# Group norm's scale and shift folded into centred copies of the output projection, with small operands built on chip

### What does this kernel compute?

```python
x = x + retention(layernorm(x), ctx)      # L0_xattn
x = x + experts(layernorm(x))             # L0_ffn: gate, top 6 of 16, SwiGLU, shared expert
x = x + gamma * channel_attention(layernorm(x), ctx)   # L1_xattn
x = x + quantised_swiglu(layernorm(x))    # L1_ffn

def retention(x, ctx):
    Q, K, V = x_h @ Wh, ctx_h @ Wh, ctx_h @ Wh          # per head h
    scores = Q @ K.T / sqrt(128)
    A = maximum(abs((scores * decay).sum(over batches)), 1)
    O = A @ V
    Y = (O - mean(O)) / sqrt(var(O) + 0.001) * gn_gamma + gn_beta
    return (relu(x @ wg_w) * Y) @ wo_w
```

### What does the change do?

Wo is loaded as before and two copies of it are made on chip, one with its rows scaled by gn_gamma and one by gn_beta. From every row its own mean is taken, and a further column (number 257) holds minus that mean, so that the product of any row of tokens with such a copy comes out with its mean over the 256 outputs already removed and with minus the mean beside it. The gate relu(x @ wg) is transposed and multiplied with the beta copy; the product (O - mean) * gate is transposed, a half at a time, and multiplied with the gamma copy; the group norm's inverse deviation multiplies that result behind the projection. The residual is kept in the same form: centred rows and minus their mean (xne). Statistics of the new rows are taken from the centred rows, after these are there.

The transposed Wh, the identity, the core's own rows of ctx (transposed) and their transposes are no longer loaded but built: the context's columns are ordered so that each core's own positions come first, and TensorE, GpSimd and ScalarE copy or transpose them. The load order, the number of fillers, the unit after which w1n's rows are reduced (12 to 15 instead of 11 to 14) and the order of a few pieces of ScalarE's and GpSimd's work change as well. w1n moves behind the fourth part of down_w.

```diff
 WARM_COPY = 2
-WARM_CTX = 5
-WARM_GN = 6
-WARM_LN = 6
+WARM_CTX = 3
+WARM_GN = 1
+WARM_LN = 2
...
 
 
-C_ID = 0
-C_FOLD = C_ID + P
+C_FOLD = 0
 C_DEC = C_FOLD + R
 C_GAM = C_DEC + H1 * ST * R
...
         wyt_done = sem("wyt_done")
-        wyt_copied = sem("wyt_copied")
+        wyt_copied = [sem(f"wyt_copied{c}") for c in range(KD)]
         proj_done = sem("proj_done")
...
+        WRT_PS, BETA_PS, KEYS_PS = bank[4][:, 0:D], bank[5][:, 0:D + 1], bank[5][:, 0:D]
+        WYT_PS, PROJ_PS = [bank[4][:, 0:P], bank[7][:, 0:P]], bank[0][:, 0:D + 1]
+        LAST_V_PS = bank[1][:, 0:ST * HD]
...
-        ROWS_AT = [11, 12, 13, 14]
+        ROWS_AT = [12, 13, 14, 15]
...
             sp.dma_start(xres[:], x).then_inc(x_in, 16)
-            sp.dma_start(wht_s, wh_t).then_inc(wht_in, 16)
+            sp.dma_start(wh_s, wh).then_inc(wh_in, 16)
+            sp.dma_start(ctxt[:, 0, :], ctx_t[0:P, :]).then_inc(ctxt_in[0], 16)
+            sp.dma_start(ctxt[:, 1, :], ctx_t[P:2 * P, :]).then_inc(ctxt_in[1], 16)
             sp.dma_start(cst[:], consts).then_inc(cst_in, 16)
-            sp.dma_start(ctxt[:, 0, :], ctx_t[0:P, :]).then_inc(ctxt_in[0], 16)
-            sp.dma_start(wh_s, wh).then_inc(wh_in, 16)
-            sp.dma_start(ctxt[:, 1, :], ctx_t[P:2 * P, :]).then_inc(ctxt_in[1], 16)
+            sp.dma_start(wo_s, wo).then_inc(wo_in, 16)
             sp.dma_start(wg_s, wg).then_inc(wg_in, 16)
...
             up_weights(0)
-            sp.dma_start(gn_s, gn).then_inc(gn_in, 16)
-            sp.dma_start(wo_s, wo).then_inc(wo_in, 16)
...
                 up_weights(k)
+            down_weights(3)
             sp.dma_start(w1n[:], w1).then_inc(w1_in, 16)
-            down_weights(3)
             down_weights(4)
-            sp.dma_start(keys[:], ctx_own).then_inc(keys_in, 16)
-            sp.dma_start(vals_t[:], ctx_own_t).then_inc(vals_in, 16)
             sp.dma_start(w2n[:], w2).then_inc(w2_in, 16)
...
+            link(nc.gpsimd.memset(ident, 1.0))
+            nc.gpsimd.affine_select(ident, ident, [[-1, P]], ALU.is_equal, 0.0, base=0, channel_multiplier=1).then_inc(ident_ready, 1)
...
             inverse_deviation()
+
+            for c in range(KD):
+                pool.wait_ge(ctxt_in[c], 16)
+                nc.gpsimd.tensor_copy(ctx_own[:, c, :].rearrange("p (b r) -> p b r", b=B),
+                                      ctxt[:, c, :].rearrange("p (b t) -> p b t", b=B)[:, :, 0:R]).then_inc(own_ready, 1)
+            pool.wait_ge(cst_in, 16)
+            pool.wait_ge(own_ready, KD)
+            nc.gpsimd.tensor_scalar(vals_t[:], ctx_own, gam3, 0.0, ALU.mult, ALU.add).then_inc(vals_scaled, 1)
+
+            pool.wait_ge(wo_mean, 2)
+            for dst, scale in ((wob, gn_beta), (wog, gn_gamma)):
+                for c in range(KD):
+                    nc.gpsimd.tensor_scalar(dst[:, c, 0:D], wo_s[:, c, :], scale[:, c:c + 1], dst[:, c, D:D + 1],
+                                            ALU.mult, ALU.add).then_inc(wo_scaled, 1)
             low_weights(0)
-
-            pool.wait_ge(w_relu, 1)
-            pool.wait_ge(gn_in, 16)
-            nc.gpsimd.tensor_tensor(wgam[:], wrel[:], gn_s[:, 0, :], ALU.mult).then_inc(w_scaled, 1)
-            nc.gpsimd.tensor_tensor(wbet[:], wrel[:], gn_s[:, 1, :], ALU.mult).then_inc(w_scaled, 1)
+            low_weights(1)
             inverse_deviation()
-            for k in range(1, 4):
+            low_weights(2)
+            inverse_deviation()
+            for k in range(3, UNITS):
                 low_weights(k)
-            inverse_deviation()
-            for k in range(4, UNITS):
-                low_weights(k)
-
-            pool.wait_ge(vals_in, 16)
-            nc.gpsimd.tensor_scalar(vals_t[:], vals_t[:], gam3, 0.0, ALU.mult, ALU.add).then_inc(vals_scaled, 1)
 
...
             statistics(0, xres[:])
             centred(0, xres[:]).then_inc(xn1_ready, 1)
...
+            dve.wait_ge(wo_in, 16)
+            link(nc.vector.tensor_reduce(wsum_o[:], wo_s, AX.X, ALU.add))
+            dve.wait_ge(cst_in, 16)
+            for dst, scale in ((wob, gn_beta), (wog, gn_gamma)):
+                nc.vector.scalar_tensor_tensor(out=dst[:, :, D], in0=wsum_o[:], scalar=-1.0 / D, in1=scale,
+                                               op0=ALU.mult, op1=ALU.mult).then_inc(wo_mean, 1)
+
             dve.wait_ge(folded, 1)
             link(nc.vector.tensor_tensor(AT_PS, AT_PS, cst[:, C_DEC:C_GAM], ALU.mult))
             link(nc.vector.tensor_scalar(floored[:], AT_PS, 1.0, None, ALU.max))
             nc.vector.scalar_tensor_tensor(out=attn[:].rearrange("p g s -> p (g s)"), in0=AT_PS, scalar=-1.0, in1=floored[:],
                                            op0=ALU.mult, op1=ALU.max).then_inc(attn_ready, 1)
-            dve.wait_ge(v_done, 4)
-            nc.vector.tensor_copy(val[:, 1, 2:4, :, :].rearrange("p b s e -> p (b s e)"), V_PS[1][1][:]).then_inc(v_copied[1], 1)
+            dve.wait_ge(v_done, 7)
+            nc.vector.tensor_copy(val[:, 1, 2, :, :].rearrange("p s e -> p (s e)"), V_PS[1][1][:, 0:ST * HD]).then_inc(v_copied[1], 1)
 
             dve.wait_ge(o_done, 1)
             statistics(1, O_PS)
-            dve.wait_ge(w_scaled, 2)
-            link(nc.vector.scalar_tensor_tensor(out=GATED_PS, in0=O_PS, scalar=mv[:, 1, 0:1], in1=wgam[:],
-                                                op0=ALU.subtract, op1=ALU.mult))
+            dve.wait_ge(w_relu, 1)
+            for c in range(KD):
+                cols = slice(c * P, (c + 1) * P)
+                nc.vector.scalar_tensor_tensor(out=wy[:, cols], in0=O_PS[:, cols], scalar=mv[:, 1, 0:1], in1=wrel[:, cols],
+                                               op0=ALU.subtract, op1=ALU.mult).then_inc(wy_ready, 1)
+            dve.wait_ge(wyt_done, 2)
+            nc.vector.tensor_copy(wyt[:, 1, :], WYT_PS[1]).then_inc(wyt_copied[1], 1)
+
+            dve.wait_ge(beta_done, 1)
+            dve.wait_ge(xn1_ready, 2)
+            link(nc.vector.tensor_tensor(shift2[:], BETA_PS, xne[:], ALU.add))
+            dve.wait_ge(proj_done, 1)
             dve.wait_ge(rstd_ready, 2)
-            nc.vector.scalar_tensor_tensor(out=wy[:], in0=GATED_PS, scalar=rstd[:, 1:2], in1=wbet[:],
-                                           op0=ALU.mult, op1=ALU.add).then_inc(wy_ready, 1)
-            dve.wait_ge(wyt_done, 1)
-            nc.vector.tensor_copy(wyt[:, 1, :], WYT_PS[1]).then_inc(wyt_copied, 1)
-            dve.wait_ge(proj_done, 1)
-
-
-            statistics(2, PROJ_PS)
-            centred(2, PROJ_PS).then_inc(xn2_ready, 1)
-            nc.vector.tensor_copy(xres[:], PROJ_PS).then_inc(x2_copied, 1)
+            nc.vector.scalar_tensor_tensor(out=xne[:], in0=PROJ_PS, scalar=rstd[:, 1:2], in1=shift2[:],
+                                           op0=ALU.mult, op1=ALU.add).then_inc(xn2_ready, 1)
+            dve.wait_ge(xn2_ready, 1)
+
+
+            statistics(2, xn)
             dve.wait_ge(x2_hi, 1)
             nc.vector.tensor_tensor(xt_lo[:].rearrange("p c q -> p (c q)"), XT_PS, xt_hi[:].rearrange("p c q -> p (c q)").bitcast(F32),
                                     ALU.subtract).then_inc(x2_lo, 1)
+            nc.vector.tensor_scalar(xres[:], xn, xne[:, D:D + 1], None, ALU.subtract).then_inc(x2_copied, 1)
 
             def gate_top():
                 dve.wait_ge(gu_done, 1)
@@ -608,7 +648,7 @@
                 nc.vector.reciprocal(sw_inv[:, a:b], sw_top[:, a:b]).then_inc(inverses_ready, 1)
 
             extra = {s: [lambda i=i: weight_rows(PIECES[i][2])] for i, s in enumerate(ROWS_AT)}
...
-            SCALE_AT = {13: range(0, 1), 14: range(1, 3), 15: range(3, 5), 16: range(5, 6)}
+            SCALE_AT = {14: range(0, 1), 15: range(1, 3), 16: range(3, 5), 17: range(5, 6)}
 
             act.wait_ge(consts_ready, 1)
             nc.scalar.activation(table[:], table[:], ACT.Exp)
+            act.wait_ge(wht_turned, 1)
+            nc.scalar.copy(wht_s, WHT_PS.rearrange("p (h e) -> p h e", h=H1)).then_inc(wht_copied, 1)
...
@@ -775,7 +817,7 @@
             nc.scalar.activation(sco[:, 0, :], SC_PS[0], ACT.Copy, scale=rstd[:, 0:1]).then_inc(scores_copied, 1)
 
             def values_copy(h, pair):
-                act.wait_ge(v_done, 2 * h + pair + 1)
+                act.wait_ge(v_done, 4 * h + 2 * pair + 2)
                 nc.scalar.copy(val[:, h, 2 * pair:2 * pair + 2, :, :].rearrange("p b s e -> p (b s e)"),
                                V_PS[h][pair][:]).then_inc(v_copied[h], 1)
 
...
-            for k in range(1, 3):
-                high_weights(k)
+            act.wait_ge(v_done, 8)
+            nc.scalar.copy(val[:, 1, 3, :, :].rearrange("p s e -> p (s e)"), LAST_V_PS).then_inc(v_copied[1], 1)
+            act.wait_ge(wrt_turned, 1)
+            nc.scalar.copy(wrt, WRT_PS.rearrange("p (h q) -> p h q", h=H1)).then_inc(wrt_copied, 1)
+            high_weights(1)
             act.wait_ge(wyt_done, 1)
-            nc.scalar.copy(wyt[:, 0, :], WYT_PS[0]).then_inc(wyt_copied, 1)
-            high_weights(3)
```

(148 more changed lines are left out.)

### What did one profiled run look like?

One profiled execution on the slowest core, in us unless ns is written; L12 is line 12 of the kernel. 1 busy time (PEld: TensorE's weight loads), 2 busy tenths in 40 slices (PEclk: granted clock), 3 DMA queues, 4 the chain that ended last, 5 costly groups with the idle time before them and its releaser, 6 DMA issues.

```text
span 82.4 us, 1399 instructions; the slowest of 8 cores (80.7 to 82.5 us)
## 1 busy us (share of the span) xinstructions
PE 73.3 (89%) x471; PEld 55.2 (67%) x471; DVE 41.5 (50%) x120; ACT 44.0 (53%) x97; POOL 45.6 (55%) x61
## 2 busy tenths in 40 slices
PE   4959999996979999999999979999996979999750
PEld 1154769962529999999999959986953738354430
DVE  1402002535163754733335399946969928398540
ACT  6001115571727999755556109763889898540200
POOL 3130000399999999999999971570386604232020
PEclk9999999999999999999999999999999999999996
DMA  1798999999999999999999972000000064000001
GB/s 29 117 232 255 334 271 321 328 291 327 288 342 326 308 330 344 293 317 399 346 274 322 271 310 118 11 0 8 0 0 0 3 245 168 0 0 0 8 0 64
DMA packets 5505, 15.66 MB, mean 190 GB/s; under 512 B 621, under 2 KB 1530, under 8 KB 5370
## 3 DMA queue, kind: packets, MB, share of 16 engines
q1 hardware_dynamic: 5498, 15.57, 60.2%
HBM read 15.43 MB, written 0.14 MB: 189 GB/s over the span
## 4 chain that ended last, share of the span: by engine, by line
PE 41%; DMA 28%; POOL 14%; DVE 8%; ACT 3%; issue 2%; SPq 1%; DVEq 0%
DMA down_w<-moe_down_dram 23%; POOL up_lo L439 10%; PE bank L862 6%; PE bank L982 5%; PE bank L995 5%; PE bank L895 5%; DMA arena<-wh_t_dram 5%; PE bank L960 4%; DVE arena L693 3%; ACT arena L823 2%; PE bank L1045 2%; PE bank L869 1%; PE bank L1109 1%; POOL rstd L432 1%; PE bank L1074 1%
## 5 line engine op out<-in xcount | busy, mean ns | idle before, releaser
L439 POOL TENSOR_TENSOR up_lo<-up_raw,up_hi 128x704 fp32r<-128x704 f32 (+1 forms) x18 | 29.9, 1691 | 10.8 <-ACT up_hi L731 10.8
L862 PE MATMUL bank<-zeros_b 128*128 128x512 bf16 x61 | 17.9, 422 | 1.2 <-DVE zeros_b L520 1.2
L982 PE MATMUL bank<-down_w,hid_t 128*128 128x256 f32 x50 | 13.6, 383 | 0.6 <-DMA down_w<-moe_down_dram 0.5
L731 ACT CAST up_hi<-up_raw 128x704 fp32r<-128x704 f32 (+1 forms) x18 | 13.8, 783 | 0.0
L960 PE MATMUL bank<-up_hi,xt_hi 128*128 128x352 f32 (+1 forms) x36 | 11.0, 386 | 0.5 <-ACT xt_hi L795 0.5
L806 ACT ACTIVATE sg<-bank,rstd 128x176 f32<-128x176 f32 x18 | 7.3, 412 | 7.1 <-PE bank L960 7.0
L589 DVE COPY hid_t<-bank 128x128 f32<-128x128 f32 (+1 forms) x18 | 6.1, 339 | 9.5 <-PE bank L972 9.3
L862 PEld LDWEIGHTS bank<-zeros_b 128*128 128x128 bf16 x61 | 6.5, 107 | 6.5 <-issue 1.3
L982 PEld LDWEIGHTS bank<-down_w,hid_t 128*128 128x128 f32 x50 | 8.3, 190 | 1.8 <-DVE hid_t L589 1.2
L960 PE MATMUL bank<-up_hi,xt_lo 128*128 128x352 f32 (+1 forms) x36 | 8.7, 324 | 0.0
L960 PE MATMUL bank<-up_lo,xt_hi 128*128 128x352 f32 (+1 forms) x36 | 8.7, 324 | 0.0
(11 more groups left out here) (157 smaller groups left out, 109.3 us busy)
## 6 DMA issues: line engine op xcount, KB each, us to landing
up_raw<-moe_up_dram SPq DMA_DIRECT2D x17, 352.0 KB, 13.6
down_w<-moe_down_dram SPq DMA_DIRECT2D x5, 640.0 KB, 17.7
w1n<-w_dram SPq DMA_DIRECT2D x1, 1408.0 KB, 17.3
arena<-ctx_t_dram SPq DMA_DIRECT2D x2, 512.0 KB, 6.7
sw_b<-sw_dram SPq DMA_DIRECT2D x1, 832.0 KB, 4.4
w2n<-w_dram SPq DMA_DIRECT2D x1, 704.0 KB, 19.6
up_raw<-moe_first_dram SPq DMA_DIRECT2D x1, 368.0 KB, 9.5
arena<-wg_dram SPq DMA_DIRECT2D x1, 256.0 KB, 7.5
```

Source lines behind the costliest of these rows:

```text
L439: nc.gpsimd.tensor_tensor(up_lo[:, k % WBUFS, 0:w], up_raw[:, k % RAWS, 0:w], up_hi[:, k % WBUFS, 0:w].bitcast(F32), ALU.subtract).then_in ...
L731: nc.scalar.copy(up_hi[:, k % WBUFS, 0:w], up_raw[:, k % RAWS, 0:w]).then_inc(w_hi, 1)
L862: mm(bank[b][:], zeros_b[:, 0:P], zeros_b[:], start=True, stop=True)
L982: last = mm(ACC, hid_t[:, e % HTS, o:o + P], down_w[:, j, :], start=False, stop=j == CH - 1)
```

### How fast was the old version?

| | |
|---|---|
| median of 3 runs | 84.84 us (83.69 to 84.96) |
| the profiled execution's own time | 84.29 us |
| its span on the slowest core, core 4 (others 80.7 to 82.4) | 82.5 us |
| granted clock, all cores | 0.989 to 1.0 |
| busy share of the span: PE, PEld | 89%, 67% |
| DVE, ACT, POOL | 50%, 53%, 55% |
| q1's packets, share of 16 DMA engines | 60.2% |
| HBM read | 15.43 MB |

### Faster or slower?

Faster: a run takes 0.62% less time than it did.

The changed kernel takes 83.62 us (median of 20 runs, 82.86 to 85.05) against 84.14 us of the kernel before (20 runs, among them the three known ahead, whose median was 84.84). The ratio is 0.9938, with an interval of [0.9912, 0.9963]: about 0.6% faster, where 3% was forecast. A second comparison, against other runs of the kernel before, gave 0.9935. Ratios leave out runs in which one die ran slower or that lie over 1.5% above the kernel's fastest; medians and ranges of times are of all runs.

The account below looks back on a forecast made before the run. An engine-by-engine attention chain, then expert units fed by saturated DMA queues, bound the kernel. Experts start 2.5 us earlier and end at about 55.1 against 57.7; tail unchanged: 84.84 - 2.5 gives about 82.3 us, range 80.8 to 83.7.

Parts of the forecast that it names:

- the last term: Expert units after TensorE's wait for VectorE ends at about 47.7 us: 7.4 us of work remain, ending at about 55.1.
- the way to no gain: w1n lands 1.5 us later than reckoned, or VectorE's reductions stretch the last units: 84.3 us; within 2% had chance 0.25.
- The three changes of the chain: Group norm: GpSimd product wait (0.39), second deviation pass and wait (0.48 + 0.41), statistics ahead of centring (0.68) go.
- 2.0 us removed: Attention chain behind the group norm: waits, second pass and statistics go, near 2.0 us; one pass of 0.48 stays.
- 0.44 added: Ahead of the attention output: transposes of the gate add 0.44 us.
- 0.7 returned: Attention chain: smaller and earlier context loads and fewer filler matmuls return about 0.7 us.
- 640 KB more ahead of it, about 450 KB less: DMA queue before w1n: more down_w, less of other loads; at 313 GB/s w1n lands near 46.3 us, against 45.79.
- the wait for down_w: Experts: TensorE's 1.51 us wait for a part of down_w queued behind w1n is removed by loading that part first.
- both waits: Experts before the change: TensorE stops 0.53 us through w1n's landing at 45.79, then 1.51 us for down_w.
- The extra work on ScalarE and GpSimd: An extra ScalarE copy and late cast of weights may cost 1 us early, inside the wait for w1n.

Follow-up runs that it names:

- second profile of the changed kernel: The changed kernel run again unaltered, beside the kernel before with new order and w1n in pieces but without the fold; ratio 0.9935 to the kernel before (10 runs).

### Why was the prediction wrong?

The main cause of the small gain is the landing of w1n, one load of 1408 KB that VectorE reduces in between the expert units. In the changed kernel the experts end 9.43 us after that landing on every core but the one whose clock fell, whatever their start, and the landing did not come earlier: in the profiled executions the first reduction began at 45.4 us before and 45.9 us after (medians of the cores), while the experts' start moved from 23.7 to 20.7. The proof is the changed kernel with the same load issued in four pieces, each waited for by itself: 0.963 of the time before (interval 0.952 to 0.974), where the change as it stands has 0.994 (0.991 to 0.996). The same cut of the load, made in the kernel before with only its load order changed, takes that from 1.018 to 0.981.

The prediction did see that the end hangs on this landing. Its sum was: w1n lands at 46.3 us, TensorE starts again at 47.7, 7.4 us of expert work remain, end at 55.1 instead of 57.7. Measured on the slowest core: 46.73, 48.05, 9.0 and 57.05. Point by point:

- The step that failed is the last term, the 7.4 us of work left behind the wait. It was taken from the kernel before, where TensorE needs 7.26 or 7.27 us from the same place to the end of the experts, on all eight cores; with w1n in pieces it needs the same. Behind a late w1n it needs 8.11 or 8.12 us on seven cores, and 9.00 on the slowest. Here are the first and the last row of this stretch: core 4 of the kernel before, then core 0 of the changed kernel, with a mean clock of 1.000, then core 1 with w1n in pieces:

```profile
50.43 0.38 PE L972 MATMUL bank<-cst,hid 128*128 128x128 f32 x2
57.69 0.43 DVE L507 BATCH_NORM_STATS2 bn<-bank 128x6 f32<-128x256 f32 x1 [0.43 <-PE bank L982]
...
48.11 0.44 PE L1031 MATMUL bank<-ident,hid 128*128 128x128 f32 x2 [1.31 <-DVE hid L621]
56.23 0.43 DVE L533 BATCH_NORM_STATS2 bn<-bank 128x6 f32<-128x256 f32 x1 [0.43 <-PE bank L1041]
...
47.88 0.38 PE L1032 MATMUL bank<-ident,hid 128*128 128x128 f32 x2
55.14 0.43 DVE L534 BATCH_NORM_STATS2 bn<-bank 128x6 f32<-128x256 f32 x1 [0.43 <-PE bank L1042]
```

- The first part of that error, 0.7 us, is on every core. When w1n is late, all four of its reductions, 3.5 us of VectorE, still stand between the hidden rows of the last units; before, only the last one was left at this place (51.19 on core 4). On core 0 TensorE's weight loads wait four times for rows that VectorE has not finished, 0.18, 0.19, 0.44 and 0.19 us, where neither core 4 of the kernel before nor core 1 with w1n in pieces has such a wait; here is the longest:

```profile
51.37 0.20 PEld L1031 LDWEIGHTS bank<-ident,hid 128*128 128x128 f32 x2 [0.44 <-DVE hid L621]
```

  A late w1n so costs more than its wait. The prediction had named this only as part of the way to no gain.
- The second part, 0.9 us, was not in the sum at all: behind the wait of 1.82 us the slowest core's granted clock falls to half, between 49.1 and 52.4 us at 0.54 in the mean, and it ends 10.32 us behind the landing instead of 9.43. Together, 0.4 us of later restart, 0.7 and 0.9 make the 2 us between the predicted end, 55.1, and the measured one, 57.05. The Trainium skill, "TensorE: Matmul & The Clock Gate", section "Part 1: The HAM clock gate", has a clock gate that passes TensorE's clock whole or halved by how busy TensorE has been; the rows agree in the two levels (1.00 and 0.50 in the profile of a second execution) and in that idle time came first. The fall explains less than half a microsecond of the time: of the twenty runs of the changed kernel the 13 without a core below 0.985 have a median of 83.3 us and the 7 with one 83.8 us.
- The chain ahead of the experts was predicted to shrink so that they start at 20.6 us. They start at 20.66 on the slowest core. The three changes of the chain behave as said: the product by halves, the deviation behind the projection and statistics beside the transposes. The prediction's own terms (2.0 us removed, 0.44 added, 0.7 returned) add up to 20.8 and not 20.6, so part of this agreement is luck.
- w1n's landing was predicted at 46.3 us: 640 KB more ahead of it, about 450 KB less. That TensorE stops for it was right, and the net held: 0.5 us later in the median of the cores, 0.9 on the slowest. The two terms by themselves look too small: with the new order alone the first reduction began 3.0 us later than before, where 2.0 were reckoned, and with the 446 KB gone 2.5 us sooner than that, where 1.4 were. These profiles were not taken side by side (the kernel before took 84.14 us beside the one and 85.32 beside the other), so the sizes are rough, and it may be luck that the two offset each other. On the queue side the trace agrees with the Trainium skill, "DMA: Bandwidth & Descriptors", section "Queues, rings and completion order", by which each DMA engine takes the descriptors of one issuer's ring in order: w1n moved back when 640 KB were put ahead of it. By its section "Why a DMA increments its semaphore by 16 and not by 1" only the full count means that all data has landed; here VectorE began on the first 384 KB without a wait once they had a semaphore of their own.
- The new order was spoken of as a help, since it removes the wait for down_w, 1.51 us on the slowest core. By itself it is none: put alone into the kernel before it removes that wait, lets w1n land later and makes the kernel 1.8% slower (ratio 1.018). Taking it back in the changed kernel decided nothing: 0.976 on two of ten runs, 0.992 by the medians of all. Starting the experts later in the changed kernel, by seven more fillers, cost nothing (0.989).
- The forecast was worked out on the core that suffered most from both waits. Of the other seven, three had no wait of 0.3 us or more of TensorE for either load before, and the ends of the experts lay between 55.9 and 57.7 us. After, all depend on w1n, whose landing differs by 1.9 us from core to core, and the slowest core counts: the median end fell by 1.3 us, the latest by 0.6.
- The extra work on ScalarE and GpSimd was put at 1 us, hidden in the wait. The experts' stage is 0.54 us longer with the fold than without (32.66 against 32.12 us, w1n in pieces in both); what makes it up was not taken apart. As long as w1n sets the end, it is hidden.
- The base hid part of the miss: 84.84 us was the median of three runs, 84.14 that of twenty. The time came out 1.3 us above the 82.3 forecast, but the gain was 0.5 us where 2.5 were forecast, a miss of 2.0. That the time lies within 0.1 us of the stated range's upper end, on the inside, owes as much to the high base as to the sum.

With w1n in pieces the fold, its loads and its fillers together give 0.981 of the same kernel without them (give or take 0.013). So even with no load in the way they are worth about 1.9%, less than the 3% forecast but more than three times what the change gained as it stands.

### What carries over to other kernels?

When a stage has two gates, its own work and a load that arrives by the clock of the DMA queue, find on every core which one the end follows: a constant distance (here 9.43 us behind the load, or 32.7 behind the start) shows it at once. Shortening the other one paid nothing here, and moving 640 KB ahead of the gating load made the kernel 1.8% slower, although it removed a wait that stands in the trace. What is left to do behind a late load is to be read with the work that the load held up, here four reductions that made 7.3 us into 8.1. A load that is used piece by piece should have a semaphore for each piece: a few lines gave 3% here (0.994 to 0.963), five times what the change as it stands gave.

### What was not expected of the hardware?

- The length of the wait alone does not decide whether the clock falls. In the second profile of the changed kernel TensorE idled for 1.82 and 2.14 us on two cores, which had a mean clock of 0.979, while on three others it idled 1.84, 1.95 and 2.02 us at the same place and the clock stayed at 1.0.
- The regularity: with no load in the way the experts' stage takes 32.11 to 32.12 us on all eight cores (32.65 to 32.69 with the fold), while its start differs by 1.3 us (1.9 with the fold) between them.
- Building the 128 x 128 identity took GpSimd 0.21 us to fill and 0.29 us to select, both before the first load was used at 3.16 us, and copying one half of the core's own context rows took 0.29 us.
